# Swapping the two arms of a data-dependent branch on TensorE

## The edit

The test is inverted and the two bodies change places. The arm that runs with these inputs is now the second one in the program and the other one lies ahead of it. Both bodies are what they were. The other hunk takes away a pair of parentheses and changes nothing.

```diff
@@ tensor engine's program
             pe.wait_ge(lo_known, 1)
             any_lo = pe.value_load(lo_total[0:1, 0:1].bitcast(i32))
-            with pe.If(any_lo == 0):
+            with pe.If(any_lo != 0):
+                main(general=True)
+            with pe.Else():
                 main(general=False)
-            with pe.Else():
-                main(general=True)
@@ sync engine's program
-            sp.wait_ge(out_stored, 16 * (N))
+            sp.wait_ge(out_stored, 16 * N)
```

## The computation

```python
def ternary(key, shape):
    return jax.random.randint(key, shape, -1, 2).astype(jnp.float32)

def tlin(x, w, s):
    return jnp.einsum('bsi,oi->bso', x, w) * s

def attn(x, w_lhs, w_rhs):
    scores = jnp.einsum('nsd,ntd->nst', x * w_lhs, x * w_rhs)
    return jnp.einsum('nst,ntd->nsd', softmax(scores, axis=2), x)

def ffn(x, ...):                      # 128 -> 512 -> 512 -> 512 -> 128
    h = silu(tlin(x, w1_w, w1_s)) * tlin(x, w2_w, w2_s)
    h = gelu(tlin(h, h1_w, h1_s), approximate=False)
    h = gelu(tlin(h, h2_w, h2_s), approximate=False)
    return tlin(h, w3_w, w3_s)

# x: (16, 512, 128) float32
x = x + layernorm(attn(layernorm(x), w_lhs, w_rhs))
x = x + layernorm(ffn(layernorm(x), ...))
```

## The kernel as it stood

| what | value |
|---|---|
| time, median of 3 runs (lowest to highest) | 508.73 us (508.54 to 509.86) |
| the profiled execution: its own time, its span | 508.73 us, 507.0 us |
| mean granted TensorE clock | 0.99 of full speed |
| TensorE matmul busy | 479.1 us, 95%, 2818 matmuls |
| ScalarE busy | 447.6 us, 88% |
| VectorE busy | 384.6 us, 76% |
| GpSimd busy | 246.1 us, 49% |
| TensorE's share of the chain that ended last | 81% |

### Profiler output for the unedited kernel

One profiled execution on the slowest core, in us unless ns is written; L12 is line 12 of the kernel. 1 busy time (PEld: TensorE's weight loads), 2 busy tenths in 40 slices (PEclk: granted clock), 3 DMA queues, 4 the chain that ended last, 5 costly groups with the idle time before them and its releaser, 6 DMA issues.

```text
span 507.0 us, 9418 instructions
## 1 busy us (share of the span) xinstructions
PE 479.1 (95%) x2818; PEld 384.5 (76%) x2818; DVE 384.6 (76%) x1154; ACT 447.6 (88%) x749; POOL 246.1 (49%) x270
## 2 busy tenths in 40 slices
PE   2979999999999999999999999999999999999992
PEld 1766878888888888878888888878777888787771
DVE  4999978696987869697886969788787877474542
ACT  4898999999989999998999999898988899777780
POOL 3556854545344554634445463545525315243453
PEclk9999999999999999999999999999999999999996
DMA  8020210211020111002011100111111000010211
GB/s 300 13 83 1 63 37 7 83 35 70 21 69 34 62 41 56 27 21 83 21 62 41 62 21 24 60 41 44 62 44 44 19 2 21 1 62 2 62 43 65
DMA packets 12557, 24.23 MB, mean 48 GB/s; under 512 B 1520, under 2 KB 1520, under 8 KB 12528
## 3 DMA queue, kind: packets, MB, share of 16 engines
q1 hardware_dynamic: 12528, 23.87, 14.2%
HBM read 15.48 MB, written 8.39 MB: 47 GB/s over the span
## 4 chain that ended last, share of the span: by engine, by line
PE 81%; ACT 9%; DVE 4%; issue 2%; DMA 2%; POOL 1%; SPq 0%; POOLq 0%; ACTq 0%; DVEq 0%
PE hid_bank L345 21%; PE hid_bank L347 21%; PE score_bank L294 5%; PE hid_bank L366 3%; PE mix_bank L331 3%; PE mix_bank L335 3%; PE mix_bank L332 3%; PE hid_bank L370 2%; PE score_bank L319 2%; PE hid_bank L371 2%; PE hid_bank L367 2%; PE w_bank L303 2%; PE score_bank L313 2%; PE score_bank L316 2%; PE w_bank L347 2%
## 5 line engine op out<-in xcount | busy, mean ns | idle before, releaser
L345 PE MATMUL hid_bank<-hB_hi,w_hi 128*128 128x512 f32 x256 | 105.4, 412 | 1.6 <-DVE hB_lo L1577 1.6
L345 PE MATMUL hid_bank<-hA_hi,w_hi 128*128 128x512 f32 x256 | 105.9, 414 | 0.9 <-DVE hA_full L1503 0.9
L347 PE MATMUL hid_bank<-hB_lo,w_hi 128*128 128x512 f32 x256 | 101.2, 395 | 0.0
L347 PE MATMUL hid_bank<-hA_lo,w_hi 128*128 128x512 f32 x256 | 100.7, 393 | 0.0
L2026 POOL TENSOR_TENSOR hC_lo<-hC_full,hC_hi 128x512 fp32r<-128x512 f32 x64 | 81.3, 1293 | 23.0 <-ACT hC_full L1163 22.8
L1499 DVE TENSOR_REDUCE neg_max<-score_bank 128x1 f32<-128x512 f32 x56 | 38.3, 687 | 37.9 <-PE score_bank L319 36.8
L1503 DVE SCALAR_TENSOR_TENSOR hA_full<-hid_bank,columns,gate 128x512 f32<-128x512 f32 x64 | 46.6, 746 | 18.6 <-ACT gate L1156 18.5
L345 PEld LDWEIGHTS hid_bank<-hB_hi,w_hi 128*128 128x128 f32 x256 | 48.2, 188 | 11.8 <-DVE hB_lo L1577 2.7
L345 PEld LDWEIGHTS hid_bank<-hA_hi,w_hi 128*128 128x128 f32 x256 | 48.2, 188 | 11.2 <-DVE hA_full L1503 2.2
L347 PEld LDWEIGHTS hid_bank<-hB_lo,w_hi 128*128 128x128 f32 x256 | 48.4, 189 | 9.7 <-DVE hB_lo L1577 0.9
L1998 POOL TENSOR_SCALAR ln_y_var_eps<-ln_y_mean_var 128x4 f32<-128x4 f32 x16 | 5.8, 360 | 102.6 <-DVE ln_y_mean_var L1494 102.6
(11 more groups left out here) (105 smaller groups left out, 1215.8 us busy)
## 6 DMA issues: line engine op xcount, KB each, us to landing
x_res<-x_dram SPq DMA_DIRECT2D x16, 256.0 KB, 2.8
out_dram<-x SPq DMA_DIRECT2D x16, 256.0 KB, 2.0
x_tail<-out_dram SPq DMA_DIRECT2D x16, 256.0 KB, 3.0
out_dram<-y_out SPq DMA_DIRECT2D x16, 256.0 KB, 2.0
x_in<-x_dram SPq DMA_DIRECT2D x15, 256.0 KB, 2.7
w_raw<-weights_dram SPq DMA_DIRECT2D x5, 512.0 KB, 6.1
x_ahead<-x_dram SPq DMA_DIRECT2D x1, 256.0 KB, 2.8
w_raw<-weights_dram SPq DMA_DIRECT2D x1, 256.0 KB, 6.2
```

What stands on the lines that cost most here:

```text
L345: nc.tensor.matmul(bank[:, :], w_hi[:, w], hi, start=first, stop=False)
L347: mm = nc.tensor.matmul(bank[:, :], w_hi[:, w], lo, start=False, stop=last and not general)
```

## On the chip

Run time went up by 0.59%.

The changed kernel took 512.03 us (median of 6 runs, 511.27 to 512.45) against 508.83 us before (median of 6, 508.20 to 509.86): a ratio of 1.0059 with an interval of 1.0046 to 1.0073. The profiled execution of the changed kernel took 512.09 us, its span 510.3 us against 507.0.

A forecast was written before the change was run, and what follows sets the result against it. TensorE, busy for 95% of the span, was taken to bound the kernel. A 2.9 us fetch stall less 0.76 and 0.4 us hidden by waits left 1.7 us, so 508.7 + 1.7 = 510.4 us, range 508.6 to 512.8 us.

The forecast's parts named there:

- Path and direction: At the branch: TensorE stands still at the jump's target until a packet is there, and this reaches the end; slower 0.52.
- Size of the stall: At the jump's target behind the branch: TensorE stalls 2.9 us, an estimate between transfer landings of 2.0 and 4.2 us.
- What hides it: Behind the branch and in the ramp: existing waits of TensorE absorb 0.76 us and 0.4 us of the stall.
- The 0.76 us: Third matmul behind the branch: it waited that long for VectorE anyway, so 0.76 us of the stall is hidden.
- The further 0.4 us: In the ramp: later waits of 0.58 and 0.41 us hide a little more of the stall, taken as 0.4 us.
- the forecast 1.7: Behind the branch: the unhidden rest of the stall, 2.9 - 0.76 - 0.4 = 1.7 us, reaches the end.
- The exit jump: Behind the executed arm: the jump that disappears gives nothing back; TensorE's last matmuls start 9 us before the end.
- That the waits hide the whole fetch: At the branch: fetch lasts at most 1.75 us, all hidden, time stays at 508.8 us; within 0.3% has chance 0.42.
- That the moved loop would stall in each turn: In the loop: bad straddling of fetch blocks stalls eight turns, 2 us or more each, some 525 us; a smaller chance.

## Afterwards

### Why the prediction was right, and where its sum was off

**Main cause.** The kernel became slower, 512.03 us for 508.83, because TensorE jumps over the unexecuted arm to instructions that haven't been fetched and stands still until a block of 16 KB has come: its gap at the branch went from 0.57 to 5.15 us, and the branch instruction itself from 0.09 to 4.67 us. With the skipped arm cut to one instruction, and test and order of the arms as changed, the gap was 0.69 us, the branch 0.22 us and the time 508.01 us; with a skipped arm of 200 instructions, 0.83 us, 0.35 us and 508.64 us. By the Trainium skill ("Runtime: NRT & Kernel Launch", Instruction fetch mechanics), a taken branch to a target outside the fetched window "forces a DMA fetch of the target page before execution can continue". The trace agrees: one 16 KB instruction packet starts inside the gap, at 32.2 us, where before the change there was none.

**Path and direction: right.** The forecast was that TensorE, busy for 95% of the span, stands still at the target of the jump until a packet of instructions is there, and that this reaches the end. Both happened. The last output's eviction is 4.03 us later than before, nearly all of the 4.35 us that had been lost by 41.58 us.

**Size of the stall: too small.** The forecast was 2.9 us, taken between the landing times of two data transfers (2.0 and 4.2 us); the gap grew by 4.58 us. The packet itself was the smaller part of it. From the stop at 30.25 us it took 2.0 us until the packet started (0.4 of them up to the start of the branch, as before the change), 1.70 us for the packet itself, and 1.5 us more until the first matmul started. Without other traffic, with the branch moved 4 us later, the whole gap was still 3.69 us.

**What hides it: half right.** The 0.76 us in which the third matmul waited for VectorE did vanish, as forecast. The further 0.4 us that later waits were to hide mostly did not: of the waits of 0.58 and 0.41 us, the first grew to 0.83 us, and behind both TensorE was 4.20 us late (its next transposes start at 47.57 us, for 43.37) where it had been 4.35 us late ahead of them. The engines that feed TensorE there had themselves been waiting for it: VectorE's waits for scores, ahead of its row maxima, grew from 36.8 to 40.6 us in total.

**The clock: missing from the sum.** In the changed kernel the granted clock fell from 2.4 to 1.2 GHz after about two microseconds of standstill and stayed low until 39 us, which cost 0.98 us of slower matmuls behind the gap. The sum as it should have been: 4.58 - 0.76 + 0.98 = 4.80 us in the ramp. In the profiled executions 0.46 us of it is offset by a quicker start ahead of the branch, which the change doesn't touch; 0.32 us is made up in small steps between 41.6 us and the last eviction; and 0.68 us comes back behind that, 0.45 of it because the last transposes of the profiled execution before fell into a low clock of their own (1.08 us for 0.63), and about 0.2 at the last addition. That leaves 3.34 us; the spans differ by 3.35 us and the medians by 3.2.

**Luck.** The time lies within the forecast range of 508.6 to 512.8 us although the loss in the ramp, 4.80 us, was 2.8 times the forecast 1.7. With all of it in the time, the kernel would have taken 508.8 + 4.8 = 513.6 us, above the range. The forecast had no term for most of what came back, and part of it is chance: the last matmul ahead of the branch ends between 30.3 and 30.7 us in the seven kernels, though they do the same work up to there, and the low clock at the last transposes comes and goes between them.

**The exit jump: taken as worth nothing, worth about 0.2 us.** The kernel before jumped over the other arm after its last matmul. The forecast was that nothing comes back from this, since TensorE's last matmuls start 9 us before the end. TensorE did have the time, although the jump took 4.77 us:

```profile
L1109 PEldq COMPARE_BRANCH  x1: 4772/4772/4772, 497.6 to 497.6; - x1
```

But two instruction packets start there, at 499.0 and 503.0 us, and none in the changed kernel, and the first of them, 1.85 us long, ran while the last output but one was being stored. By the trace 15 of the 16 parts of that store had landed by 500.95 us and the last only at 503.10 us. The store took 4.9 us, for 2.7 to 3.0 us in the six kernels without an exit jump, and GpSimd's last addition waited 1.69 us for it instead of 1.48 for VectorE. That the packet held up that part is inferred from these times; no run isolates it, and 0.2 us is below the scatter of the medians. The two kernels without an exit jump and without a stall at the branch took 0.9980 (0.9969 to 0.9991) and 0.9997 (0.9986 to 1.0009) of the time before; why the first gained 0.2%, about 1 us, isn't shown. The low clock at the last transposes is another matter: it fell at 497.2 us, ahead of the exit jump, and two kernels without such a jump had it too (1.09 us with the skipped arm cut to its ramp, 1.02 us with filler in it).

**The rivals.** That the waits hide the whole fetch failed with its size: 4.58 us is more than 1.75. That the moved loop would stall in each turn didn't happen: the loop's eight turns take as long as before (the shift is 4.2 us ahead of it and 4.1 us behind). In both kernels two instruction packets start in its first turn, at 82.2 and 103.9 us before and 86.2 and 107.6 us after, and none in the other seven.

**What the forecast didn't see.** The cost depends on where the target lies in its block. With 114 instructions of filler at the end of the skipped arm, which never run, the kernel took 513.99 us: a second gap of 1.06 us came after the ninth matmul. With the skipped arm cut to its ramp, the target lay nearer still to the end of its block, and the kernel took 514.85 us with gaps of 4.15 and 1.76 us. A skipped arm of 2,023 instructions was thus cheaper than one of 353. Where a target lies in its block was not read off directly: it was counted in the program and set by the second gap of one kernel, and the filler confirmed it.

### What to carry to other kernels

Put the arm of a branch that usually runs directly behind the test, and the rare one behind it, when the arms are longer than what has been fetched ahead; a short arm may stand anywhere, as here one of 200 instructions. A far jump on the engine that bounds the kernel is priced by the idle gap, here 3.7 to 5.2 us, plus the matmuls that then run at the lower clock, less the waits that stood right behind it. With the usual arm first, TensorE's program ends with a far jump over the rare arm; here it took 4.77 us but TensorE had some 9 us to spare, and what it seems to have cost is 0.2 us, by a store that it delayed. Two versions of a kernel that differ only in code that never runs can differ by 2 us, by where a target falls in its 16 KB block.

### What the runs showed of the hardware

- The branch instruction on TensorE, by its own row: 0.09 us where the arm that runs stands directly behind it, 0.22 us for a jump over one instruction, 0.35 us over 200, and 3.38, 3.67, 3.75 and 4.67 us for the four jumps to a target that had not been fetched.
- Such a far jump in parts: from the start of the branch to the start of the instruction packet 1.0 us with no other transfer under way and 1.2 to 1.6 us amid transfers; 0.93 to 1.02 us for the packet in three kernels and 1.70 us in the changed kernel; from the packet's end to the end of the branch 1.4 us in all four.
- The next block is asked for 0.5 to 0.7 us after work has resumed, and not together with the first.
- Backward jumps of the loop (214 instructions of the program, 390 with the weight loads, 1.5 packets) fetch nothing once it has been through its first turn: no instruction packet on TensorE's queue between 105 and 325 us before the change.
- In all four kernels that stood still at the branch (3.69 to 5.15 us) the clock was at 1.2 GHz during or just after the gap, which cost 1.0 to 2.1 us, more where TensorE had resumed before the clock fell. It fell 1.9 us after TensorE had stopped in the changed kernel and 3.6 to 5.1 us after it in the other three, so what a standstill costs in clock differed from kernel to kernel. In the two kernels with gaps of 0.69 and 0.83 us it stayed at 2.4 GHz there.
